# Another order of work in a token tower with gathered experts, a gate in four operations, and a last tile that ends in four pieces

**Trace summary.** How to read it: one execution, slowest core, us unless ns; L and a number is a source line. 1 busy time by engine, 2 the same in 40 slices (tenths; PEclk the granted TensorE clock), 3 DMA queues, 4 the chain that set the end, 5 groups by cost and what they waited for, 6 DMA issues and landing times.

```text
span 904.9 us, 13635 instructions
## 1 busy us (share of the span) xinstructions
PE 665.3 (74%) x3986; PEld 515.7 (57%) x3986; DVE 654.2 (72%) x2990; ACT 378.8 (42%) x1435; POOL 496.8 (55%) x516
## 2 busy tenths in 40 slices
PE   2876888799797778687788888788877867453227
PEld 0111136677576657676676688677666756353226
DVE  3888976867988999587887878788876666481223
ACT  0000005545264557257554574655472572152225
POOL 0000000000177777777777777777777777777774
PEclk9999999979799999788889797897988577676658
DMA  9999982000033333333333333333333333333332
GB/s 341 373 373 373 373 318 83 1 1 2 18 104 103 104 100 105 105 103 105 105 104 105 106 105 103 105 102 104 107 105 104 107 102 104 105 105 105 105 107 79
DMA packets 55366, 118.97 MB, mean 131 GB/s; under 512 B 8947, under 2 KB 38011, under 8 KB 54907
## 3 DMA queue, kind: packets, MB, share of 16 engines
q0 software_dynamic: 24576, 67.14, 25.5%
q1 hardware_dynamic: 29996, 46.38, 14.7%
q10 hardware_dynamic: 720, 4.57, 1.3%
HBM read 117.01 MB, written 1.05 MB: 130 GB/s over the span
## 4 chain that ended last, share of the span: by engine, by line
POOL 27%; PE 23%; DVE 21%; issue 11%; ACT 9%; DMA 9%; SPq 1%; PEldq 0%; POOLq 0%; DVEq 0%; PEld 0%; ACTq 0%
POOL ring L327 27%; DMA ring<-weight 7%; PE ps L1602 5%; PE ps L1675 4%; PE ps L1570 4%; DVE ring L800 4%; ACT mask_mem L464 2%; PE ps L1664 2%; ACT eqk L389 2%; PE ps L1533 2%; PE ps L1654 1%; DMA ring<-table,idx_all 1%; DVE mask_mem L1032 1%; PE ps L1636 1%; DVE besti L963 1%
## 5 line engine op out<-in xcount | busy, mean ns | idle before, releaser
L327 POOL DMA_INDIRECT ring<-table,idx_all x512 | 496.6, 970 | 399.7 <-DVE idx_all L1006 243.6
L1675 PE MATMUL ps<-ring,mask_mem 128*128 128x128 f32 x992 | 139.9, 305 | 60.1 <-ACT mask_mem L464 59.9
L464 ACT ACTIVATE mask_mem<-fc_sb,val 128x128 f32<-128x128 f32 x496 | 151.2, 405 | 67.6 <-DVE val L1053 53.3
L1032 DVE SCALAR_TENSOR_TENSOR mask_mem<-ring,q_now 128x128 f32<-128x128 f32 x496 | 110.9, 287 | 86.7 <-DMA ring<-table,idx_all 86.1
L1675 PEld LDWEIGHTS ps<-ring,mask_mem 128*128 128x128 f32 x992 | 135.8, 221 | 65.0 <-ACT mask_mem L464 62.1
L1479 PE MATMUL ps<-ring,x_mem 128*64 128x512 f32 x312 | 87.1, 640 | 22.2 <-DVE ring L800 19.1
L800 DVE TENSOR_TENSOR ring<-ring,mask_mem 128x1024 f32<-128x1024 f32 x75 | 87.2, 1221 | 15.8 <-DMA ring<-weight 15.7
L389 ACT ACTIVATE eqk<-ps,nmax 128x64 f32<-128x64 f32 x256 | 76.4, 343 | 35.4 <-DVE nmax L864 35.4
L1602 PE MATMUL ps<-rhs_v,t8t 128*128 128x128 f32 (+1 forms) x512 | 73.3, 296 | 16.5 <-DVE t8t L933 9.2
L1602 PEld LDWEIGHTS ps<-rhs_v,t8t 128*128 128x128 f32 x512 | 69.9, 213 | 25.8 <-issue 14.2
L1479 PEld LDWEIGHTS ps<-ring,x_mem 128*64 128x64 f32 x312 | 17.8, 141 | 91.6 <-DVE ring L800 83.0
(11 more groups left out here) (154 smaller groups left out, 1095.2 us busy)
## 6 DMA issues: line engine op xcount, KB each, us to landing
ring<-weight SPq DMA_DIRECT2D x25, 1536.0 KB, 12.2
ring<-table,idx_all POOLq DMA_INDIRECT x512, 2.8
mats<-packed ACTq DMA_DIRECT2D x1, 2820.0 KB, 15.0
mask_mem<-mask SPq DMA_DIRECT2D x1, 2496.0 KB
ring<-weight SPq DMA_DIRECT2D x2, 768.0 KB, 10.9
x_mem<-x_t SPq DMA_DIRECT2D x1, 1248.0 KB
mats<-packed ACTq DMA_DIRECT2D x1, 845.0 KB, 4.5
fc_sb<-fconst ACTq DMA_DIRECT2D x1, 576.0 KB, 7.1
```

Of the source, the lines that this page charges most:

```text
L327: pool.indirect_dma_start(out=rows_got[:, s, :], out_offset=None, in_=table, in_offset=bass.IndirectOffsetOnAxis(ap=idx_all[:, t, s:s + 1] ...
L464: last = nc.scalar.activation(diag[:, m % 2, k, :], ident, ACT.Copy, scale=val[:, s:s + 1])
L1032: v.scalar_tensor_tensor(prod[:, k, :], rows_got[:, s, 0:P], 1.0, q_now[:, :], ALU.mult, ALU.mult, accum_out=xd[:, s:s + 1]).then_inc(dott ...
L1675: last = mm(bank(UP, 0, P), diag[:, m % 2, k, :], rows_got[:, s, P:2 * P], start=(s == 0), stop=(s == SLOTS - 1))
```

**Timings so far.**

| | before |
|---|---|
| median of the runs | 906.56 us |
| the profiled execution's own time | 906.68 us |
| its span | 904.9 us |
| mean granted TensorE clock | 0.853 |
| busy in the span: PE, DVE, ACT, POOL | 665.3, 654.2, 378.8, 496.8 us |
| gathers (L327) | 512, mean 970 ns, median 949 ns |
| first and last gather start at | 243.7 and 895.8 us |

**Computes.**

```python
h = einsum('bg,egp->bep', x, weight * mask) + bias            # 64 x 16 x 128 = 1024 tokens of 128
a = layernorm(h)                                              # tower: input projection, then
a = fast_ff(a, 0); a = ffn(a); a = fast_ff(a, 1)              # delta rule over 16 steps, FFN, delta rule
h = h + a
q = layernorm(h)                                              # product keys: 8 heads, 2 x 128 keys
s, idx = top_k(einsum('nhcf,hcef->nhce', q @ Wq.T + bq, keys), 8)
best_s, best = top_k(all 64 sums of pairs, 8)                 # 8 heads x 8 = 64 experts a token
x = gelu(einsum('nd,nhkd->nhk', q, w_down[best]))             # gelu in its tanh form
out = h + einsum('nhk,nhkd->nd', x * softmax(best_s), w_up[best])
```

**Modification.** It alters the order of the calls in the prologue and the steps of ScalarE, VectorE and TensorE, with the waits and the fillers (`keep_busy`) that go with it. The cube and the gate take two operations each instead of three and two: the constant moves into the first product, and the product with the weight stands ahead of the wait for the tanh. The last 16 slots are worked off in pieces of 8, 4, 2 and 2, and the last piece's diagonals are all made by VectorE. Below, `...` marks what is left out; the lists of ScalarE and TensorE are reordered in the same manner.

```diff
-        PIECES = (..., (SLOTS - SP, SLOTS - SP // 2), (SLOTS - SP // 2, SLOTS))
+        PIECES = (..., (SLOTS - SP, SLOTS - SP // 2), (SLOTS - SP // 2, SLOTS - 2), (SLOTS - 2, SLOTS))
...
             def cube / last_cube
-                line.did(v.tensor_tensor(g1, xd, xd, ALU.mult))
+                line.did(v.scalar_tensor_tensor(g1, xd, 0.044715, xd, ALU.mult, ALU.mult))
                 line.settle()
-                line.did(v.tensor_scalar(g2, g1, 0.044715, 1.0, ALU.mult, ALU.add))
-                line.settle()
-                v.tensor_tensor(g3, g2, xd, ALU.mult).then_inc(u_ready, 1)
+                v.scalar_tensor_tensor(g3, g1, 1.0, xd, ALU.add, ALU.mult).then_inc(u_ready, 1)
             def gate / last_gate
+                line.did(v.tensor_tensor(g4, xd, w_now, ALU.mult))
                 dve.wait_ge(th_ready, ...)
-                line.did(v.scalar_tensor_tensor(g4, th, 1.0, xd, ALU.add, ALU.mult))
                 line.settle()
-                v.tensor_tensor(val, g4, w_now, ALU.mult).then_inc(val_ready, 1)
+                v.scalar_tensor_tensor(val, th, 1.0, g4, ALU.add, ALU.mult).then_inc(val_ready, 1)
...
 VectorE, prologue
                 add_rows(1)
+                maxima(0, 0, 0)
                 norm_group(1)
-                maxima(0, 0, 0)
+                scale_keys(0, 0)
                 maxima(0, 0, 1)
-                scale_keys(0, 0)
                 scale_queries(0, 0)
...
                 add_first(0)
                 norm_start(0)
-                add_rows(3)
-                norm_group(3)
-                add_bias(0)
+                maxima(1, 0, 1)
                 move_far(1, 0, 0)
                 pick_near(1, 0)
-                move_outs(1, 0, 0)
+                add_bias(0)
                 move_far(1, 0, 1)
+                scale_queries(1, 0)
+                add_rows(3)
+                substitute(1, 0, 0)
                 end_feed(0)
                 norm_second(0, None)
...
                 add_right(1, 0, 1)
+                norm_group(3)
                 scale_queries(0, 1)
...
                 hand_over_query(0)
+                norm_second(1, None)
+                residual(1)
+                scale_queries(2, 0)
+                key_tops(0, 0)
+                key_tops(0, 1)
+                pair_tops(0, 0, H // 2)
+                pair_numbers(0, 0, H // 2)
                 move_far(2, 0, 0)
                 pick_near(2, 0)
                 move_far(2, 0, 1)
-                key_tops(0, 0)
-                move_outs(2, 0, 0)
-                key_tops(0, 1)
-                pair_tops(0, 0, H // 2)
-                pair_numbers(0, 0, H // 2)
...
 VectorE, step (order of the calls around the search of tile t)
-    dot(c, 4), substitute(f, 0, 0), substitute(f, 0, 1), residual(m), gate(c, 0), spread_inverse(f, 0, 0),
-    spread_inverse(f, 0, 1), key_tops(t, 0), key_tops(t, 1), finish(d), key_tops(t, 2), key_tops(t, 3),
-    dot(c, 5), gate(c, 1), maxima(m, 1, 0), add_right(f, 0, 0), pair_tops(t), pair_numbers(t)
+    substitute(f, 0, 0), substitute(f, 0, 1), spread_inverse(f, 0, 0), gate(c, 0), key_tops(t, 0), gate(c, 1),
+    key_tops(t, 1), spread_inverse(f, 0, 1), key_tops(t, 2), key_tops(t, 3), finish(d), maxima(m, 1, 0),
+    move_outs(f, 0, 0), add_right(f, 0, 0), pair_tops(t), pair_numbers(t)
...
 TensorE, prologue (before and after its layer 1 of tile 0 hands over to the search)
-    turn_norm(0, 4), score_keys(2, 0, 1), product_queries(0, 0), turn_queries(2, 0), turn_group(3), key_products(0, 0)
+    turn_norm(0, 4), product_queries(0, 0), key_products(0, 0), score_keys(2, 0, 0), key_products(0, 1)
```

More of the change, by code:

```diff
@@ L316, in _, with end_part @@
         def _(pool):
+            def end_part(s):
+                if s >= SLOTS - 2:
+                    return 1
+                return 0 if s >= SLOTS - SP // 2 else s // SP
             for t in range(TILES):
@@ L325, in _ @@
                     for s in range(CS * c, CS * (c + 1)):
-                        landed = got[0] if t == LAST and s >= SLOTS - SP // 2 else got[s // SP]
+                        landed = got[end_part(s)] if t == LAST else got[s // SP]
                         pool.indirect_dma_start(
@@ L477, in last_diagonals @@
                     act.wait_ge(up_done, at(LAST, PARTS, PARTS - 3 + n))
-                for s in range(first, end if n < 2 else end - 2):
+                for s in range(first, end):
                     last = nc.scalar.activation(diag[:, s // SP % 2, s % SP, :], ident, ACT.Copy, scale=val[:, s:s + 1])
@@ L611, in step @@
                 if f is not None:
-                    exps(f, 0, 0)
                     exps(f, 0, 1)
+                if c is not None:
+                    gelu(c, 0)
                 if t is not None:
                     move_last(t, 1, 0)
+                if f is not None:
+                    move_scaled(f, 0)
+                if t is not None:
+                    move_last(t, 1, 1)
+                    move_out(t, 1)
+                if f is not None:
+                    move_keys(f, 0)
                 if behind is not None:
@@ L618, in step @@
                 if c is not None:
[L619 to L627, removed]
+                    top_exp(c)
                 if f is not None:
                     move_slabs(f, 0)
+                if behind is not None:
+                    diagonals(d, 7)
+                if m is not None:
+                    move_norm(m, 3)
                 if t is not None:
                     move_norm(t, 4)
[L632 to L636, removed]
                     product_queries(t, 0)
-                    product_queries(t, 1)
+                if c is not None:
+                    gelu(c, 1)
+                if f is not None:
+                    move_queries(f, 0)
                 if c is not None:
                     diagonals(c, 0)
+                if t is not None:
+                    product_queries(t, 1)
                 if f is not None:
                     move_first(f, 0, 0)
+                    move_first(f, 0, 1)
                 if c is not None:
                     diagonals(c, 1)
-                    gelu(c, 1)
-                if f is not None:
-                    move_first(f, 0, 1)
+                if m is not None:
+                    beta(m, 1)
+                if c is not None:
+                    diagonals(c, 2)
                 if m is not None:
@@ L650, in step @@
                 if c is not None:
-                    diagonals(c, 2)
+                    diagonals(c, 3)
                 if m is not None:
-                    beta(m, 1)
                     move_keys(m, 1)
-                if c is not None:
-                    gelu(c, 2)
                 if f is not None:
@@ L1152, in prologue @@
                 add_rows(1)
+                maxima(0, 0, 0)
                 norm_group(1)
-                maxima(0, 0, 0)
+                scale_keys(0, 0)
                 maxima(0, 0, 1)
-                scale_keys(0, 0)
                 scale_queries(0, 0)
+                pick_near(0, 0)
+                move_far(0, 0, 0)
+                move_far(0, 0, 1)
                 move_outs(0, 0, 0)
[L1159 to L1162, removed]
                 substitute(0, 0, 0)
@@ L1225, in prologue @@
                 move_far(2, 0, 1)
[L1226 removed]
+                key_tops(0, 2)
+                move_outs(2, 0, 1)
+                substitute(2, 0, 0)
+                substitute(2, 0, 1)
                 move_outs(2, 0, 0)
[L1228 to L1233 removed]
                 spread_inverse(2, 0, 0)
                 maxima(1, 1, 0)
[L1236 removed]
                 key_tops(0, 3)
                 spread_inverse(2, 0, 1)
+                pair_tops(0, H // 2, H)
                 maxima(1, 1, 1)
                 add_right(2, 0, 0)
+                add_right(2, 0, 1)
+                dot(0, 0)
+                scale_queries(1, 1)
                 scale_keys(1, 1)
[L1242 to L1244 removed]
+                dot(0, 1)
                 pair_numbers(0, H // 2, H)
[L1246 removed]
+                add_first(2)
+                pick_near(1, 1)
                 move_far(1, 1, 0)
                 move_far(1, 1, 1)
[L1249 to L1252 removed]
                 move_outs(1, 1, 0)
[L1254 removed]
+                maxima(3, 0, 0)
                 substitute(1, 1, 0)
@@ L1257, in prologue @@
                 spread_inverse(1, 1, 0)
-                add_first(2)
                 spread_inverse(1, 1, 1)
+                move_outs(1, 1, 1)
+                maxima(3, 0, 1)
                 scale_keys(3, 0)
-                dot(0, 1)
                 add_right(1, 1, 0)
@@ L1264, in prologue @@
                 add_right(1, 1, 1)
+                dot(0, 2)
+                norm_start(2)
+                weights(0)
                 scale_queries(3, 0)
-                norm_start(2)
-                dot(0, 2)
-                weights(0)
                 add_second(1)
@@ L1271, in prologue @@
                 dot(0, 3)
```

(228 more changed lines are left out.)

408 lines of the change are left out of this document (175 added, 233 removed).

**Effect.** The edit hardly moved the run time (+0.39%).

| | before | after |
|---|---|---|
| median | 908.07 us (5 runs, 906.39 to 909.86) | 911.15 us (5 runs, 910.15 to 911.74) |
| ratio, 95% interval | | 1.0039, [1.0024, 1.0054] |
| span of the profiled execution | 904.9 us | 908.4 us |
| first gather starts at | 243.67 us | 242.81 us |
| first to last gather | 652.09 us | 657.40 us |

The change made the kernel slower by 0.4%. The three rows of times in the middle split it: the start came 0.9 us earlier, the end is 1.0 us shorter, and the stream of gathers between them is 5.3 us longer: 3.5 us in all, the difference of the spans. TensorE, VectorE and POOL are less busy, ScalarE only 2.4 us more, and TensorE's mean clock is higher; so the loss is waiting, and it lies in the stream.

What follows compares the result with a forecast made beforehand. The prediction took the gathers on POOL to bound the kernel; 5.5 us saved before the first gather and about 1.2 us in the tail, summed as 6.5 us, gave 900 us, between 893 and 909.

Steps and rivals of the forecast that it cites:

- the gathers bound this kernel and run almost back to back: POOL: 512 gathers, a stream of about 652 us; after tile 0's indices only 0.4 us more lost to indices.
- reordering a step buys nothing by itself: Step lists: a reorder gains nothing unless the stream of gathers waits.
- tile 5's indices came just as POOL needed them: Steps: tile 5's indices end at 653.4, just as POOL gets to them, so the steps have no slack there.
- the way to the other side: Steps: 3 us longer each, four cost 12 us against 6.5 saved, 912 us; slower by over 0.3% had chance 0.22.
- 6.5 us saved: Whole kernel: 5.5 us up to the first gather and about 1.2 us in the tail, summed as 6.5 us.
- three pieces save 5.5 us up to the first gather: Before the first gather: tile 0's maxima 1.5 us, group 3's normalization 2.5 us, tile 2's far blocks 1.5 us.
- Tile 0's first maxima, counted 1.5 us earlier: Prologue: maxima start at 144.10 behind group 1's normalization (about 3 us); ahead of it, about 1.5 us earlier.
- the 2.5 counted on the normalization of group 3: Prologue: it stands between tile 0's first norm and its FFN's end; 2.5 of its 4 us counted as saved.
- the far blocks of tile 2: Prologue: moved behind tile 0's search; 1.5 of about 2.7 us counted, as key products are ready only just before.
- the tail is about 1.2 us shorter: After the last landing: half the dots, one operation less in cube and behind tanh, half the products save about 1.2 us.

Runs made afterwards that it cites:

- the other three runs with waits: Changed kernel with up(c, 3) ahead of select_rows: 908.87 us; changed kernel with old step lists: 907.87 us; kernel before with norm behind dots: 910.44 us.

**Why the prediction was wrong.**

The main cause of the slowdown is one call's place. In the new step VectorE runs the FFN's layer norm (2.7 us) behind the dot products that wait for a tile's 32nd gather, and in front of the norm that opens the search for the next tile's indices; POOL then waited 1.2 to 2.1 us for the indices of each of tiles 2 to 5. With that call alone put back ahead of the dots the changed kernel took 904.42 us, ratio 0.9970 [0.9951, 0.9989] to before, instead of 1.0039 [1.0024, 1.0054]: 0.7%, or some 6 us, hang on it, and no gather after the first waited for anything but issue. With that call alone moved behind the dots in the kernel before, the time rose by 0.5%, to 910.44 us (1.0050 [1.0018, 1.0083]); there the delay reached POOL by another way, through waits of up to 3.5 us for the weighted sum, while the indices stayed in time. So that this place costs time is shown in both kernels; by which waits it does so depends on the rest of the list. With the norm put back the search itself ran shorter too, at a higher clock (in tile 3's step 2.5 us of 4.3 us); that this follows from the norm's place is not shown apart.

Point by point:

- That the gathers bound this kernel and run almost back to back: right, and it decided the case. POOL is busy for 54% of the span, yet it is POOL's waiting that made the kernel slower. The Trainium skill (Perfetto Trace Analysis, Identifying the Most-Contended Engine) says that the most-contended engine is the one with the highest occupancy. Counted over the whole span that would be VectorE (71%; TensorE, which the page judges by weight loads and not by matmul time, has 57%), and a kernel with 7.3 us less VectorE work (646.9 us after 654.2) was the slower one. Counted over the gathers alone, from 244 to 896 us in the kernel before, it is POOL with 495.5 us of 652, ahead of TensorE's 472.0 and VectorE's 468.5, and there the trace agrees.
- That reordering a step buys nothing by itself, and so the steps enter the sum with nothing: this is the step that failed, since the new order does make the stream wait. The forecast saw that tile 5's indices came just as POOL needed them, gave a loss of 3 us a step as the way to the other side (912 us), and then left it out of the sum. The stream lost 5.3 us, where 0 was forecast. The change's full lists held the sign, though the diff as cut above does not show this call: the norm passed from one side of the dots, which wait for a gather, to the other. In a list that is worked in order, what is put behind a wait joins the wait's chain; VectorE idled 3.28 us at that wait, longer than the 2.7 us of the norm. That the 912 us lie near the measured 911.15 us is luck: they set 12 us lost against 6.5 us saved, and the profiles show 5.3 against 1.8.
- That three pieces save 5.5 us up to the first gather: mis-sized. It is 0.9 us in the profiled execution, and less over all profiles: in four with the new prologue the first gather starts at 242.16 to 244.32 us (mean 243.3), in two with the old one at 243.55 and 243.67. In the profiled execution the pieces came to this. Tile 0's first maxima, counted 1.5 us earlier, did start 0.9 us earlier, but the second half of them now stood behind the normalization of group 1 (148.60 us for 144.94), and tile 0's first norm began 0.8 us later (174.29 for 173.51). From there to the norm at the FFN's end it took 9.5 us and not 10.8: 1.4 us for the 2.5 counted on the normalization of group 3. The stretch from tile 0's `h_tok` to its search, which the far blocks of tile 2 left, is 0.5 us shorter, for the 1.5 counted. With 1.1 us between these two stretches the search opened 2.2 us earlier, at 230.70 us and not at 232.91, and of that it lost 1.3 us again between its first and second maxima:

```profile
232.91 0.91 DVE best L960 x4
...
235.58 0.89 DVE best L960 x4
```

  That is the kernel before, 2.67 us from one to the other (start, duration, what). After the change it is 4.01 us, to 234.71:

```profile
228.98 1.62 PE ps L1659 x8
230.59 2.00 PE ps L1565 x4
232.60 2.02 PE ps L1659 x8
234.71 0.90 DVE best L966 x4
```

  Eight key products took 2.02 us there, against 1.16 us for the same group before, and the four products that stand between the two groups 2.00 us, against 1.10 us for four of the same shape before. The difference goes with the clock. The windows of the changed kernel from 224 us (stretch; length; PE, PEld, DVE, ACT, POOL busy; granted clock; DMA share; GB/s):

```profile
224.00:228.00 4.00, 1.54 (x10) 1.11 (x9) 3.44 (x19) 2.31 (x10) 0.00 (x0) 1.00 0.00 0
228.00:232.00 4.00, 3.02 (x12) 2.50 (x12) 2.81 (x13) 1.49 (x5) 0.00 (x0) 0.69 0.00 0
232.00:236.00 4.00, 4.00 (x16) 3.16 (x15) 2.05 (x14) 0.00 (x0) 0.00 (x0) 0.50 0.01 2
```

  The same windows of the kernel before:

```profile
224.00:228.00 4.00, 3.76 (x24) 2.74 (x23) 3.11 (x15) 2.17 (x6) 0.00 (x0) 1.00 0.00 0
228.00:232.00 4.00, 2.77 (x22) 2.46 (x21) 3.64 (x16) 3.26 (x10) 0.00 (x0) 1.00 0.00 0
232.00:236.00 4.00, 3.99 (x30) 3.32 (x29) 3.85 (x18) 0.65 (x2) 0.00 (x0) 1.00 0.01 2
```

  In the new order TensorE was busy for 1.54 of 4 us while VectorE made tile 0's norm; then the granted clock fell from full (2.4 GHz) to half (1.2 GHz). The Trainium skill (TensorE: Matmul & The Clock Gate, What's actually happening) says that "the default state is throttled, and activity releases the throttle"; the rows of the changed kernel agree. But that the new order is why it fell is not shown. The same old prologue ran once more, in the run with only the norm moved in the kernel before, with TensorE as busy as there, and the clock fell all the same:

```profile
224.00:228.00 4.00, 3.89 (x23) 3.17 (x24) 3.34 (x19) 1.71 (x4) 0.00 (x0) 1.00 0.00 0
228.00:232.00 4.00, 2.76 (x22) 2.33 (x21) 3.77 (x13) 3.35 (x10) 0.00 (x0) 0.99 0.00 0
232.00:236.00 4.00, 4.00 (x16) 3.04 (x15) 2.89 (x16) 0.00 (x0) 0.00 (x0) 0.50 0.01 2
```

- That the tail is about 1.2 us shorter: nearly right. From the last gather's start to the end of the span it is 8.00 to 8.14 us in the four profiles with the new end and 9.12 us in both with the old, a gain of 1.0 us. Two dots took 0.52 us for the 1.02 us of four. From the last landing on, where the forecast counted, the gain is 1.4 us (4.9 us after 6.3), and the landing itself took 0.5 us longer (3.26 us after 2.79).
- The saving of 6.5 us (its terms, 5.5 and 1.2, add up to 6.7; nothing hangs on the difference) would have come to some 2.5 us even without the loss: the changed kernel with the norm put back is 2.5 us below before (904.42 against 906.88 us, the median of before beside it).

**What to carry to other kernels.**

Where one engine issues a stream almost without gaps, and what feeds it arrives only just in time, read a reorder of the other engines' lists by their waits: for each call that passed a wait, ask whether it was ready before, and what chain it now stands in. Work that is ready goes ahead of the wait, most of all if VectorE idles there anyway. And a piece taken out of the chain up to the stream's start is worth only what the chain behind it leaves of it: here the search opened 2.2 us earlier, and the first gather started 0.9 us earlier.

**What the runs showed of the hardware that had not been expected.**

- A gather that waits shifts all behind it, but the stream does not grow by the whole wait: the gaps before the gathers summed to 164.4 us after the change and 156.5 us before, 7.9 us more, and the stream was 5.3 us longer. The 512 gathers themselves took 494.0 us in sum and not 496.6 us; they took 496.4 us in the run without waits, and 494.1 to 494.5 us in the other three runs with waits.
- The last gather's landing took 3.26, 3.22 and 3.12 us in three profiles with the end in four pieces, and 2.79 and 2.80 us in two with the end in three. What lengthens it was not tried.
- The same prologue list gave first gathers from 242.16 to 244.32 us in four profiles; differences of 1 us in one profile's start are no finding.
- TensorE's clock was not the same in two profiles of one prologue list: from 232 to 236 us it was granted 1.00 in one and 0.50 in the other, after TensorE had been busy for 3.76 and 2.77, and for 3.89 and 2.76, of 4 us. The first gather started at 243.67 and 243.55 us all the same.
